# Second convolution: the input products summed by TensorE, the per-token scale's functions and the gates moved in their engines' order

**Profiler page.** How to read it: one execution, slowest core, us unless ns; L and a number is a source line. 1 busy time by engine, 2 the same in 40 slices (tenths; PEclk the granted TensorE clock), 3 DMA queues, 4 the chain that set the end, 5 groups by cost and what they waited for, 6 DMA issues and landing times.

```text
span 1352.5 us, 24669 instructions
## 1 busy us (share of the span) xinstructions
PE 1064.0 (79%) x6631; PEld 813.4 (60%) x6693; DVE 951.5 (70%) x1631; ACT 892.8 (66%) x1721; POOL 730.3 (54%) x833
## 2 busy tenths in 40 slices
PE   5999999987998889888968347777777777767735
PEld 4888888876777777777755235444544455444412
DVE  3766666763777777777656566777777777777793
ACT  4666666643788887878877955666666766666640
POOL 4333333332465554555441157787877878777802
PEclk9999999996999898989977757898998989898867
DMA  3222222222344343333339012222222222227410
GB/s 78 50 59 60 62 62 62 62 48 63 71 102 94 85 93 77 90 87 80 71 70 139 19 32 47 48 47 47 51 65 47 47 47 53 63 47 121 76 24 8
DMA packets 331059, 86.29 MB, mean 64 GB/s; under 512 B 325978, under 2 KB 330632, under 8 KB 331016
## 3 DMA queue, kind: packets, MB, share of 16 engines
q1 hardware_dynamic: 329784, 85.13, 29.3%
q0 software_dynamic: 512, 0.53, 0.2%
q10 hardware_dynamic: 720, 0.12, 0.0%
HBM read 60.30 MB, written 25.43 MB: 63 GB/s over the span
## 4 chain that ended last, share of the span: by engine, by line
PE 44%; ACT 25%; POOL 12%; issue 9%; DVE 8%; ACTq 1%; DMA 1%; POOLq 0%; DVEq 0%
PE bank L745 9%; PE bank L724 8%; PE bank L691 3%; ACT L1113 3%; PE bank L734 3%; ACT L1112 3%; PE bank L710 3%; POOL zone L619 2%; POOL zone L588 2%; PE bank L655 2%; PE bank L917 2%; PE bank L701 2%; PE bank L902 2%; POOL zone L517 2%; ACT zone L1278 2%
## 5 line engine op out<-in xcount | busy, mean ns | idle before, releaser
L524 POOL TENSOR_TENSOR zone<-zone 128x512 f32<-128x512 f32 x128 | 135.5, 1059 | 215.4 <-ACT zone L985 208.6
L517 POOL TENSOR_TENSOR zone<-zone 128x512 f32<-128x512 f32 x128 | 137.4, 1073 | 87.1 <-DVE zone L1387 70.8
L534 POOL TENSOR_TENSOR zone<-zone 128x512 f32<-128x512 f32 x64 | 81.3, 1270 | 189.0 <-DVE zone L1422 189.0
L724 PE MATMUL bank<-zone 64*128 64x128 f32 x1024 | 150.4, 288 | 12.1 <-issue 6.8
L655 PE MATMUL bank<-ident,zone 128*128 128x128 f32 x384 | 64.2, 293 | 109.6 <-POOL zone L524 104.3
L724 PEld LDWEIGHTS bank<-zone 64*128 64x128 f32 x1024 | 125.7, 190 | 37.5 <-issue 37.5
L745 PE MATMUL bank<-zone 128*128 128x64 f32 x1024 | 132.7, 287 | 10.3 <-ACT zone L1037 10.3
L1399 DVE TENSOR_REDUCE zone<-zone 128x8 f32<-128x512 f32 x128 | 87.2, 681 | 71.7 <-ACT zone L975 71.5
L745 PEld LDWEIGHTS bank<-zone 128*128 128x128 f32 x1024 | 130.3, 206 | 11.3 <-ACT zone L1037 11.3
L975 ACT ACTIVATE zone<-zone 128x512 f32<-128x512 f32 x128 | 80.3, 628 | 77.7 <-POOL zone L517 77.5
L655 PEld LDWEIGHTS bank<-ident,zone 128*128 128x128 f32 x384 | 46.1, 148 | 120.9 <-POOL zone L524 82.0
(11 more groups left out here) (224 smaller groups left out, 2702.1 us busy)
## 6 DMA issues: line engine op xcount, KB each, us to landing
zone<-in_x SPq DMA_DIRECT2D x192, 128.0 KB, 2.4
zone<-x_d SPq DMA_DIRECT2D x128, 128.0 KB, 2.4
head_d<-zone SPq DMA_DIRECT2D x64, 128.0 KB, 2.0
zone<-head_d SPq DMA_DIRECT2D x64, 128.0 KB, 2.5
x_d<-zone SPq DMA_DIRECT2D x64, 128.0 KB, 2.1
out<-zone SPq DMA_DIRECT2D x64, 128.0 KB, 2.2
zone<-in_L_ffn_weight SPq DMA_DIRECT2D x8, 512.0 KB
A<-in_L_ffn_weight SPq DMA_DIRECT2D x4, 512.0 KB
```

The source lines that it names most:

```text
L517: nc.gpsimd.tensor_tensor(flat(r.dst[m]), flat(r.src[m]), across(r.stats[m][:, 1, :]), ALU.subtract)\
L524: nc.gpsimd.tensor_tensor(flat(r.dst[m]), flat(r.dst[m]), across(r.stats[m][:, 4, :]), ALU.mult)\
L724: mm = nc.tensor.matmul(psS[h][:, q * P:(q + 1) * P], xT[m][r, c], yT[m][r, c], start=False, stop=q == HALF - 1)
```

**Old kernel.**

| quantity | value |
|---|---|
| time, median of 3 (lowest to highest) | 1355.47 us (1349.26 to 1355.78) |
| profiled execution: its time, its span | 1354.55 us, 1352.5 us |
| busy over the span: TensorE, VectorE, ScalarE, GpSimd | 79%, 70%, 66%, 54% |
| stretch 1060 to 1120 us (in the second convolution): busy TensorE, VectorE, ScalarE, GpSimd | 44.25, 47.40, 39.84, 47.52 us of 60 |
| granted TensorE clock, 1060 to 1120 us | 0.91 |
| granted TensorE clock, 1080.6 to 1084.4 us | 0.50 |
| granted TensorE clock, 1096.7 to 1099.6 us | 1.00 |
| GpSimd idle until L985 (the per-token scale), 880 to 1280 us | 78.9 us in 25 waits |
| L603 and L605 on GpSimd, 880 to 1280 us | 19.7 us in 27, 19.6 us in 27 |
| first and last start of L588 (A products) | 817.2 and 1288.1 us |

**Reference program.**

```python
forget_gate = sigmoid(x_ri @ Wf + bf + 2.0)
input_gate = sigmoid(x_ri @ Wi + bi)
delta = softplus(x_ri @ Wd + bd) * 0.1
# Ar, Ai, Br, Bi_: one value for each pixel and channel
Bx_r = Br * x_r - Bi_ * x_i
Bx_i = Br * x_i + Bi_ * x_r
inp_r = delta[..., :c] * input_gate[..., :c] * Bx_r
inp_i = delta[..., c:] * input_gate[..., c:] * Bx_i
def step(h_state, _):
    h_r, h_i = h_state
    Ah_r = Ar * h_r - Ai * h_i
    Ah_i = Ar * h_i + Ai * h_r
    return ((fg_r * Ah_r + inp_r, fg_i * Ah_i + inp_i), None)
# 16 steps from zero; x_ri is _ln_c(x), and x = x + result
```

**Patch.**

- GpSimd no longer subtracts and adds the B products (`bx_r`, `bx_i`). TensorE sums them into the PSUM tile `big` with the same `complex_sum` as the A products, at the end of a step, behind the determinant matmuls, which move there from the front of the next step.
- VectorE takes the summed B products from `big` and multiplies them by `m0` into `bx` (`u`), behind `p4` and the sums. `m0` is formed one step earlier, and lies in SBUF.
- GpSimd's order: B products of the next group, which wait for the sum `bx_ps` of the current group, and then the A products of the current group.
- TensorE's order: transposes, A products' sum, `centred`, logits, determinant, B products' sum, gates.
- ScalarE's `rstd` of the input rows moves from the front of a step to a place behind `squares`, one step earlier.

```diff
--- before.py
+++ after.py
@@ -186,8 +186,8 @@
 
         taken[0] = rows_end
         gl = [carve(3, K, C) for _ in range(2)]
-        bx = [carve(K, C) for _ in range(2)]
-        gf, ua = carve(K, C), carve(K, C)
+        bx = carve(K, C)
+        gf, ua, m0 = carve(K, C), carve(K, C), carve(K, C)
         m_, n_ = ([carve(K, CH) for _ in range(4)] for _ in range(2))
         tr, de = ([carve(K, CH) for _ in range(2)] for _ in range(2))
         d2, d4, d8, V4, V8, inv, y_, a0 = (carve(K, CH) for _ in range(8))
@@ -268,7 +268,7 @@
             "xT_ps", "xT", "y_ps", "yT", "v_ps", "val", "s0_ps", "s1_ps", "peak0", "peak1", "sub0", "sub1", "exp0", "exp1",
             "pT0_ps", "pT1_ps", "pT0", "pT1", "av0_ps", "av1_ps", "den", "rden", "att", "comb",
             "skip_ps", "skip", "comb_ps", "hid", "w2_ps", "xb", "rows_new", "tT_ps", "tT", "logits_ps", "logits",
-            "centred_ps", "tsqT", "ln_e", "rstd_e", "det_ps", "mu_ps", "gates_ps", "grown", "logged", "gates", "soft", "negated", "lnd", "inv", "bias", "vector_did", "ahead_did", "own_did", "squared",
+            "centred_ps", "tsqT", "ln_e", "rstd_e", "det_ps", "bx_ps", "mu_ps", "gates_ps", "grown", "logged", "gates", "limited", "soft", "negated", "lnd", "inv", "bias", "vector_did", "ahead_did", "own_did", "squared",
             "ew_in", "cand", "ffn_v", "ffn_a", "ffn_t", "gathered", "scattered")}
         s_xin = [sem(f"xin_loaded{i}") for i in range(2)]
         s_hst = [sem(f"head_stored{i}") for i in range(2)]
@@ -298,9 +298,9 @@
             return v.unsqueeze(2).broadcast_to([P, K, n])
 
 
-        V_OPS = ("m0", "u", "V2", "p4", "V4", "p8", "V8", "p16", "x", "y", "nb", "b", "a0", "gf", "a", "ua",
+        V_OPS = ("V2", "p4", "u", "V4", "p8", "V8", "p16", "x", "y", "nb", "b", "a0", "gf", "a", "ua",
                  "hb", "h")
-        AHEAD = ("m1", "m2", "m3", "m4", "bx_r", "bx_i", "s", "ff", "t", "d")
+        AHEAD = ("m1", "m2", "m3", "m4", "s", "ff", "t", "d")
         OWN = ("p1", "p2", "p3", "p4")
 
         def v_did(st, op, k=0):
@@ -580,32 +580,29 @@
             def conv1(st):
                 if st.on(2):
                     scale(st, 2, 2, INPUT)
-                if st.on():
-                    pool.wait_ge(s["vector_did"], v_did(st, "u"))
-                    pool.nop(nofuse=True)
-                    u = by_image(bx[st.slot()])
-                    for i, (p, h) in enumerate(((Are, re), (Aim, im), (Are, im), (Aim, re))):
-                        nc.gpsimd.tensor_tensor(by_image(m_[i]), plane(p, st), u[:, :, :, h], ALU.mult)\
-                            .then_inc(s["own_did"], 1)
                 if st.on(1):
                     m = st.slot(1)
                     xr = by_image(flat(xn[m]))
                     pool.wait_ge(s["plane_sb"], CHUNKS * 2)
                     pool.wait_ge(s["xn"], 2 * NG + st.group(1) + 1)
                     if st.on(0):
-                        pool.wait_ge(s["ahead_did"], ahead_did(st, "bx_i"))
-                    if st.on(-1):
-                        pool.wait_ge(s["vector_did"], v_did(st, "ua", -1))
+                        pool.wait_ge(s["bx_ps"], st.group() + 1)
                     for i, (p, h) in enumerate(((Bre, re), (Bim, im), (Bre, im), (Bim, re))):
                         nc.gpsimd.tensor_tensor(by_image(n_[i]), plane(p, st, 1), xr[:, :, :, h], ALU.mult)\
                             .then_inc(s["ahead_did"], 1)
-                    pool.wait_ge(s["ahead_did"], ahead_did(st, "m2", 1))
-                    nc.gpsimd.tensor_tensor(bx[m][:, :, re], n_[0], n_[1], ALU.subtract).then_inc(s["ahead_did"], 1)
+                if st.on():
+                    pool.wait_ge(s["vector_did"], v_did(st, "u"))
+                    pool.nop(nofuse=True)
+                    u = by_image(bx)
+                    for i, (p, h) in enumerate(((Are, re), (Aim, im), (Are, im), (Aim, re))):
+                        nc.gpsimd.tensor_tensor(by_image(m_[i]), plane(p, st), u[:, :, :, h], ALU.mult)\
+                            .then_inc(s["own_did"], 1)
+                if st.on(1):
                     pool.wait_ge(s["ahead_did"], ahead_did(st, "m4", 1))
-                    nc.gpsimd.tensor_tensor(bx[m][:, :, im], n_[2], n_[3], ALU.add).then_inc(s["ahead_did"], 1)
                 if st.on(3):
                     centre(st, 3, 2, INPUT)
                 if st.on(1):
+                    m = st.slot(1)
                     fr, fm = gl[m][:, 0, :, re], gl[m][:, 0, :, im]
                     pool.wait_ge(s["gates"], st.group(1) + 1)
                     if st.on(-1):
@@ -902,10 +899,10 @@
                     mm = nc.tensor.matmul(big[:, :, half], w[:, :], products[v], start=first, stop=not first)
                 mm.then_inc(s[done], 1)
 
-            def gates(st, k):
+            def gates(st, k, *which):
                 m, g = st.slot(k), 2 * NG + st.group(k)
                 pe.wait_ge(s["xT"], g + 1)
-                for w in range(3):
+                for w in which:
                     if st.on(k - 1):
                         pe.wait_ge(s["soft" if w == 2 else "grown"], st.group(k))
                     o = bank[:, GATES + w, :]
@@ -915,15 +912,10 @@
                     for i in range(G):
                         c = slice(i * P, (i + 1) * P)
                         mm = nc.tensor.matmul(o[:, c], xT[m][:, c], Wgblk[:, w, :], start=False, stop=i == G - 1)
-                mm.then_inc(s["gates_ps"], 1)
+                if which[-1] == 2:
+                    mm.then_inc(s["gates_ps"], 1)
 
             def conv1(st):
-                if st.on():
-                    if st.on(-1):
-                        pe.wait_ge(s["vector_did"], v_did(st, "ua", -1))
-                    pe.wait_ge(s["ahead_did"], ahead_did(st, "d"))
-                    nc.tensor.matmul(beta, ident[:, :], tr[st.slot()], start=True, stop=False)
-                    nc.tensor.matmul(beta, negated[:, :], de[st.slot()], start=False, stop=True).then_inc(s["det_ps"], 1)
                 if st.on(-1):
                     m, g = st.slot(-1), st.group(-1)
                     pe.wait_ge(s["rows_new"], NG + g + 1)
@@ -935,15 +927,15 @@
                     mm.then_inc(s["tT_ps"], 1)
                 if st.on(2):
                     transposes(st, 2, 2)
+                if st.on():
+                    pe.wait_ge(s["own_did"], own_did(st, "p4"))
+                    complex_sum(m_, "mu_ps")
                 if st.on(-1):
                     pe.wait_ge(s["tT"], NG + g + 1)
                     if st.on(-2):
                         pe.wait_ge(s["logits"], NG + g)
                     nc.tensor.matmul(psV, centred[:, :], tT.rearrange("p g i -> p (g i)"), start=True, stop=True)\
                         .then_inc(s["centred_ps"], 1)
-                if st.on():
-                    pe.wait_ge(s["own_did"], own_did(st, "p4"))
-                    complex_sum(m_, "mu_ps")
                 if st.on(-1):
                     pe.wait_ge(s["tsqT"], g + 1)
                     for w, v in ((gate_blk[1], tT), (averaged, tsqT.rearrange("p (g i) -> p g i", g=G))):
@@ -953,8 +945,18 @@
                             mm = nc.tensor.matmul(psV[q, o:o + G * P // 2].rearrange("p (g i) -> p g i", g=G), w[:, :], v[:, :, q],
                                                   start=True, stop=True)
                     mm.then_inc(s["logits_ps"], 1)
+                if st.on(1):
+                    if st.on():
+                        pe.wait_ge(s["vector_did"], v_did(st, "ua"))
+                    pe.wait_ge(s["ahead_did"], ahead_did(st, "d", 1))
+                    nc.tensor.matmul(beta, ident[:, :], tr[st.slot(1)], start=True, stop=False)
+                    nc.tensor.matmul(beta, negated[:, :], de[st.slot(1)], start=False, stop=True).then_inc(s["det_ps"], 1)
+                    if st.on():
+                        pe.wait_ge(s["rows_new"], NG + st.group(1))
+                    pe.wait_ge(s["ahead_did"], ahead_did(st, "m4", 1))
+                    complex_sum(n_, "bx_ps")
                 if st.on(2):
-                    gates(st, 2)
+                    gates(st, 2, 0, 1, 2)
 
             pe.wait_ge(s["negated"], 1)
             pe.wait_ge(s["bias"], 3 * PARTS)
@@ -1243,8 +1245,6 @@
                 nc.scalar.activation(stat[m][:, 1, :], stat[m][:, 0, :], ACT.Identity, scale=1.0 / C).then_inc(s["mean"], 1)
 
             def conv1(st):
-                if st.on(2):
-                    rstd(st, 2, 2, INPUT)
                 if st.on():
                     act.wait_ge(s["vector_did"], v_did(st, "p4"))
                     square(quad, V2)
@@ -1290,6 +1290,7 @@
                     scale_square(st.n + 3)
                 if st.on(3):
                     squares(st, 3, 2, INPUT)
+                    rstd(st, 3, 2, INPUT)
                 if st.on(1):
                     act.wait_ge(s["ahead_did"], ahead_did(st, "d", 1))
                     if st.on():
@@ -1603,18 +1604,10 @@
```

(27 more changed lines are left out.)

**Forecast.** The prediction took a new loop through all four engines in the second convolution as the bound: some 18.8 us a group, 3.2 us longer, over about 30 groups 96 us, so 1450 us, range 1422 to 1476 us.

**After the run.** Change in run time: +12.1%.

| quantity | before | after |
|---|---|---|
| time, median | 1355.62 us | 1519.17 us |
| profiled execution: its time, its span | 1354.55, 1352.5 us | 1526.43, 1524.4 us |
| busy: TensorE, VectorE, ScalarE, GpSimd | 1064.0, 951.5, 892.8, 730.3 us | 1180.1, 943.9, 896.5, 681.3 us |

The ratio is 1.1214, with a 95% interval of 1.1148 to 1.128: slower by 164 us, where 94 us (1450 us) had been forecast. GpSimd is busy for 49 us less and VectorE for 8 us less, TensorE for 116 us more.

The account below looks back on a forecast made before the run.

Parts of the forecast that it names:

- the new loop: Second convolution, from the end of GpSimd's `d` through TensorE and ScalarE back to it: 18.4 us a group at full clock.
- The step that failed: TensorE in the new loop: determinant matmuls 1.2 us, B sum an estimated 1.9 us, half its half-clock 3.8 us.
- a sum now and then at half clock: TensorE's sums in the new loop: occasional half clock, as in the stage so far, makes 18.4 us some 18.8 us.
- 15.6 us a group: Second convolution before the change: two groups take 31.16 us, 15.6 us each, the forecast's starting period.
- 30 periods: Second convolution: about 30 groups in steady state, each 3.2 us longer, give 96 us.
- fill and drain: Outside the steady state of the second convolution: fill, drain and the other stages stay as they were.
- The other side of the forecast: Second convolution: unseen slack breaks the loop, GpSimd's order sets the pace, about 2 us less, near 1295 us; faster 0.07.

**Why the prediction was wrong in size and right in direction.**

**The main cause.** The change ties the four engines into longer loops through TensorE's queue. Before it a group took 15.30 us; after it 20.39 us, which is 157.8 of the 171.9 us between the profiled executions. In the new loop GpSimd may start the next group's input products (B products) only when TensorE has summed the current group's; behind them come the state products (A products), their sum, the centring matmul, ScalarE's square, the gates' logarithm and exponential, and GpSimd's last products, which release TensorE's determinant and sum again. It was shown by putting back the order alone, with TensorE's work unchanged: with the centring matmul ahead of the state products' sum and the gates ahead of the determinant the kernel took 1414.3 us instead of 1519.2. A part of the same loss is the low clock of the determinant and the input products' sum, which stand in this loop: with the new order kept and TensorE's idle time filled, so that they ran at 1.00, the kernel took 1443.2 us. The two gains, 105 and 76 us, are together more than the 164 us of the change, so they overlap.

**The loop was forecast rightly.** The forecast took this loop step by step from durations of the kernel before and came to 18.4 us a group at TensorE's full clock. With TensorE's idle time filled by matmuls that nobody reads, so that the granted clock was 1.00, the loop took 17.97 us.

**The step that failed is the size given to the determinant and the input products' sum in the new loop, that is the clock assumed for them.** The forecast priced the determinant at 1.2 us and the input products' sum at 1.9 us, full clock, and allowed 0.4 us a group for a sum now and then at half clock, as in the kernel before, whose stretch had been granted 0.91. In the changed kernel the two took 5.4 us together, at a granted clock of 0.52, in every group, behind 4.6 us in which TensorE stood idle. With the idle time filled they took 2.9 us at 1.00. The difference is 2.4 us a group by the two periods (20.39 and 17.97 us), and 76 us of the measured time (1519.2 to 1443.2 us). 0.4 of the 2.4 us had been allowed for, and the rest of the loop had been sized 0.4 us too long (18.4 against 17.97 us), so the forecast period of 18.8 us was 1.6 us short, 49 us over 31 periods. Smaller terms go the same way: the forecast started from 15.6 us a group where the whole stage gives 15.30 (9 us), counted 30 periods where there are 31 (3 us), and left fill and drain unchanged, which grew by 6.3 and 7.8 us (14 us). Together, before rounding, these are the 76 us by which the measured difference of the profiled executions exceeds the forecast (171.9 - 96); between the medians, 69 us lie between 1450 and 1519 us.

The Trainium skill, "TensorE: Matmul & The Clock Gate", section "HAM oscillation — how this bites in real kernels", describes a kernel whose TensorE waits in every round and therefore starts each round at the low rate. This trace agrees: 4.6 us of idle time and then 0.52 for 5.4 us in the period read, and 119.5 us of such idle time in 26 waits from 880 to 1420 us.

**What the forecast did not see** is a second loop of nearly the same length. In TensorE's new order the input sum and the gates stand between the determinant and the transposes of the residual rows, which followed the determinant directly before, and ScalarE's copy of these transposes stands ahead of its squares and the gates' exponential, which GpSimd and with it the next determinant wait for. ScalarE waits 6.2 us for the transposes in each group. With the centring matmul alone put back ahead of the state products' sum, which shortens the first loop only, the kernel took 1504.1 us, 15 us less: the second loop is 0.5 us a group shorter than the first. This did not move the time, since the longer of the two sets it, but it means that the centring matmul's place alone doesn't repair the kernel.

**The move of the gates alone**, ahead of the determinant, which cuts the second loop only, gave 1521.4 us, and shows that the low clock isn't bound to an instruction. Determinant and input sum ran at 1.00, in 3.0 us, but TensorE now stood idle for 4.0 us ahead of the state products' sum, and this sum and the centring matmul took 5.4 us at 0.52 instead of 2.9 us. The move only shifted TensorE's long wait within the first loop, and what stood behind the wait paid.

**The other side of the forecast**, a faster kernel near 1295 us, rested on GpSimd losing two operations a group and part of its wait for the per-token scale. GpSimd was busy for 49 us less in the whole kernel, and this wait fell from 78.9 us in 25 waits (880 to 1280 us) to 24.4 us in 26 (880 to 1420 us). But the place of the scale's functions alone did not end the wait: with both of TensorE's orders put back, and the scale's functions left where the change has them, it was 65.7 us in 24 waits again (880 to 1280 us). In the changed kernel GpSimd waited instead for the input sum (99.7 us in 27 waits) and for the gates (135.5 us in 26).

**What stays open.** With both orders put back a group still takes 16.94 us, 1.64 us more than before the change. The state products' sum ran at the low clock there too, behind 2.9 us of idle time: it took 3.4 us at 0.56, and 2.0 us at 1.00 in the changed kernel. By an estimate from these two durations the clock makes up 1.4 of the 1.64 us, as the sum stands on the loop that is left; no run tested it. TensorE's queue also holds the added sum. Three more parts of the change were not measured alone: GpSimd's new order (input products ahead of state products), the scale's functions on ScalarE, and the earlier `m0` on VectorE.

**What to carry to other kernels.**

When engines of a software pipeline release each other in a ring, write down the ring after the change and add its durations, with each engine's fixed order; the engine with the most busy time needn't set the pace, and the way in which work is taken off it can lengthen the ring, as here from 15.30 to 20.39 us a group. The Trainium skill, "Perfetto Trace Analysis", section "Optimization Strategy", advises to find the gaps of the engine of interest and the semaphore that ends each; here these gaps, 3.7 and 5.2 us a group on GpSimd, name the two edges of the ring at once. Look for a second ring of nearly the same length before an edit: here the two edits of the order gave 15 us less and 2 us more alone, and 105 us less together. Price the matmuls behind a new wait of TensorE of the size seen here (2.9 to 4.6 us) at the low clock: they ran at 0.52 to 0.56.

**What the runs showed of the hardware.**

More work on TensorE made the kernel faster: 4.1 us of unread matmuls in each group's idle time raised the mean granted clock of the profiled execution from 0.867 to 0.941 and took 76 us off. Also, the low clock moved with the idle time: behind 4.6 us of it the determinant and the input sum ran at 0.52, and when the order put 4.0 us of it elsewhere, the matmuls behind that place ran at 0.52, and the determinant and the input sum at 1.00.
